# Mix stages of a hybrid layer kernel: projection moved to the end of a slot, counts behind the transposes, power of the variance ahead of all scatters

## The diff under test

All in `mix`. The pipeline gets one slot more of depth. On TensorE the slot becomes: transposes of batch u - 2, then counts and `up` of batch u - 3, gate, `down`, and the whole projection of batch u at the end. VectorE normalises batch u - 2 first, then adds the projection of batch u - 1 (made one slot ago) and takes its moments, and only then places batch u - 3. GpSimd makes the power of batch u - 1 ahead of all 16 scatters of batch u - 3. ScalarE copies the transposes before the two Silu. The waits for PSUM banks follow the new order.

```diff
             def slot(u, item):
-                if x := item(2):
-                    wait_apart(eng, C, M.index_ready, x.n + 1)
-                    scatter(x, range(0, HT))
-                if y := item(0):
+                if y := item(1):
                     norm.gpsimd(eng, C, y.n)
-                if x:
-                    scatter(x, range(HT, QT))
-
-            pipeline(eng, B, R, 3, slot)
+                if z := item(3):
+                    wait_apart(eng, C, M.index_ready, z.n + 1)
+                    scatter(z, range(QT))
+
+            pipeline(eng, B, R, 4, slot)
             for u in range(R):
                 eng.wait_ge(M.scattered[u], B // R * PICKS * 16)
 
@@ -977,48 +975,47 @@
                 eng.tensor_tensor(hid[:, m, :], act[:, m, :], p_3[m][:], ALU.mult).then_inc(hid_ready, 1)
 
             def slot(u, item):
-                if z := item(2):
+                if x := item(2):
+                    norm.applied(eng, C, lambda t: C.x[:, x.n, t, :], x.n, lambda t: h2[x.p][:, t, 0:D],
+                                 lambda: wait_apart(eng, C, M.scattered[x.p], x.turn * (PICKS * 16)), normed)
+                if y := item(1):
+                    residual(y, [p[:].rearrange("p t d -> p (t d)") for p in p_y], y_psum[y.p % 2], uses(y) + 1, x_done)
+                    wait_apart(eng, C, x_done, (y.n + 1) * 2)
+                    norm.moments(eng, C, lambda t: C.x[:, y.n, t, :], y.n)
+                if z := item(3):
                     chain = Chain(eng, placing, z.n * PLACE_STEPS)
                     place(eng, C, M, z.p, z.n, chain, z.turn * (PICKS * 16))
                     assert chain.n == PLACE_STEPS, chain.n
-                if x := item(1):
-                    norm.applied(eng, C, lambda t: C.x[:, x.n, t, :], x.n, lambda t: h2[x.p][:, t, 0:D],
-                                 lambda: wait_apart(eng, C, M.scattered[x.p], x.turn * (PICKS * 16)), normed)
-                if z:
                     gated(z, 0)
                     gated(z, 1)
-                if y := item(0):
-                    residual(y, [p[:].rearrange("p t d -> p (t d)") for p in p_y], y_psum[y.p % 2], uses(y) + 1, x_done)
-                    wait_apart(eng, C, x_done, (y.n + 1) * 2)
-                    norm.moments(eng, C, lambda t: C.x[:, y.n, t, :], y.n)
                 if x:
                     chain = Chain(eng, routing, x.n * ROUTE_STEPS)
                     probabilities(eng, C, M, x.n, chain)
-                if x:
                     chosen(eng, C, M, x.p, x.n, chain)
                     assert chain.n == ROUTE_STEPS, chain.n
                 if z:
                     residual(z, [p[:] for p in p_x], z_psum, z.n + 1, z_done)
 
-            pipeline(eng, B, R, 3, slot)
+            pipeline(eng, B, R, 4, slot)
 
         @block.scalar
         def _(eng):
             def slot(u, item):
-                if z := item(2):
+                if x := item(2):
+                    eng.wait_ge(h2t_psum, x.n + 1)
+                    wait(eng, up_psum, x.n * DK - DK)
+                    for k in range(DK):
+                        eng.activation(h2t[x.p % 2][:, k, :], p_x[k][:], ACT.Copy).then_inc(h2t_ready, 1)
+                if z := item(3):
                     for m in range(DK):
                         eng.wait_ge(up_psum, z.n * DK + (m + 1))
                         wait(eng, hid_ready, z.n * DK - DK + (m + 1))
                         eng.activation(act[:, m, :], p_1[m][:], ACT.Silu).then_inc(act_ready, 1)
-                if x := item(1):
-                    eng.wait_ge(h2t_psum, x.n + 1)
-                    wait(eng, up_psum, x.n * DK - DK)
-                    for k in range(DK):
-                        eng.activation(h2t[x.p % 2][:, k, :], p_x[k][:], ACT.Copy).then_inc(h2t_ready, 1)
+                if x:
                     eng.wait_ge(M.logit_ready, x.n + 1)
                     eng.activation(M.score[:, :, 0:E], M.score[:, :, 0:E], ACT.Exp).then_inc(M.exp_ready, 1)
 
-            pipeline(eng, B, R, 3, slot)
+            pipeline(eng, B, R, 4, slot)
 
         @block.tensor
         def _(eng):
@@ -1044,7 +1041,7 @@
 
             def turned(x):
                 eng.wait_ge(normed, x.n + 1)
-                wait(eng, hid_ready, x.n * DK)
+                wait(eng, z_done, x.n * 2 - 2)
                 for k in range(DK):
                     for t in range(QT):
                         ins = eng.transpose(p_x[k][:, t * P:(t + 1) * P], h2[x.p][:, t, k * P:(k + 1) * P], C.ident[:])
@@ -1059,9 +1056,11 @@
                                          start=(k == 0), stop=(k == DK - 1))
                 ins.then_inc(M.gate_psum, 1)
 
-            def up(x, m):
+            def up(x, m, following):
                 if m == 0:
                     wait(eng, hid_ready, x.n * DK - 1)
+                elif following:
+                    eng.wait_ge(h2t_ready, (following.n + 1) * DK)
                 else:
                     wait(eng, z_done, x.n * 2)
                 for p, w in ((p_1[m], C.sw1), (p_3[m], C.sw3)):
@@ -1092,22 +1091,20 @@
                 ins.then_inc(z_psum, 1)
 
             def slot(u, item):
-                if z := item(2):
-                    up(z, 0)
+                if x := item(2):
+                    turned(x)
+                if z := item(3):
                     counts(z)
-                    up(z, 1)
-                if y := item(0):
-                    projected(y, range(0, HT))
-                if x := item(1):
-                    turned(x)
-                if y:
-                    projected(y, range(HT, QT))
+                    up(z, 0, x)
+                    up(z, 1, x)
                 if x:
                     gate(x)
                 if z:
                     down(z)
-
-            pipeline(eng, B, R, 3, slot)
+                if w := item(0):
+                    projected(w, range(QT))
+
+            pipeline(eng, B, R, 4, slot)
```

More of the change, by code:

```diff
@@ L924, in slot @@
                     eng.dma_start(oT[y.p % 2][:], src).then_inc(oT_loaded[y.p % 2], 16)
-                if x := item(3):
+                if x := item(4):
                     wait_apart(eng, C, z_done, (x.n + 1) * 2)
                     eng.dma_start(T["xs"][0:TOKENS, :].rearrange("(b t p) d -> b p t d", t=QT, p=P)[x.n], C.x[:, x.n, :, :]).then_inc(x_stored, 16)
-            pipeline(eng, B, R, 3, slot)
+            pipeline(eng, B, R, 4, slot)
             for u in range(2):
```

## The program it belongs to

```python
x = x + attention(layernorm(x))        # its last product, o @ W_O, is the "projection" here
h = layernorm(x)                       # (x - mean) / sqrt(var + 1e-5)
scores = softmax(h @ wg.T)             # 32 experts in 8 groups; best 4 groups kept, then best 4 experts
pos = (cumsum(one_hot(idx)) * one_hot).sum(-1) - 1      # row of a token in its expert's list
buf_tok = full(...).at[dest].set(tok)                   # tokens are gathered by expert
z = silu(h @ sw1) * (h @ sw3) @ sw2    # shared expert
x = x + y_experts + z
```

## Baseline

| what | value |
|---|---|
| time, median of 3 (range) | 2788.42 us (2786.96 to 2797.18) |
| profiled execution: its own time / its span | 2798.21 us / 2796.6 us |
| busy share: PE, DVE, ACT, POOL | 86%, 56%, 48%, 46% |
| mix a: first projection to start of the last scatter | 500.9 to 715.6 us |
| mix b: first projection to start of the last scatter | 2035.2 to 2327.2 us |
| mix b, 2060 to 2270 us: PE, DVE, POOL busy of 210 us; PE clock | 186.96, 94.47, 93.98; 0.90 |
| mix a, 520 to 680 us: PE, DVE, POOL busy of 160 us; PE clock | 130.70, 108.70, 107.29; 0.88 |
| mix a, one slot on VectorE (L816 at 569.74 and again at 593.45 us) | 23.7 us |

### Profiler output for the unedited kernel

One profiled execution on the slowest core, in us unless ns is written; L12 is line 12 of the kernel. 1 busy time (PEld: TensorE's weight loads), 2 busy tenths in 40 slices (PEclk: granted clock), 3 DMA queues, 4 the chain that ended last, 5 costly groups with the idle time before them and its releaser, 6 DMA issues. The chain is left out here.

```text
span 2796.6 us, 49157 instructions
## 1 busy us (share of the span) xinstructions
PE 2417.8 (86%) x15468; PEld 1784.4 (64%) x15468; DVE 1554.6 (56%) x3654; ACT 1338.6 (48%) x3213; POOL 1283.9 (46%) x1353
## 2 busy tenths in 40 slices
PE   4799999688499999389999999999888884999993
PEld 2343333455499999366666666666566654999993
DVE  3678887566255555256665665655534452555551
ACT  1367777122255555246655565656501112565551
POOL 0100000377378888523333333333314463878885
PEclk8789999888799999689999999999989987999996
DMA  3123332243478787521111111111134434787775
GB/s 91 61 83 118 122 109 99 84 147 123 149 167 181 163 180 170 97 72 52 56 49 45 56 52 46 52 55 53 62 138 143 143 108 146 165 182 161 175 168 101
DMA packets 214983, 309.34 MB, mean 111 GB/s; under 512 B 19646, under 2 KB 170130, under 8 KB 214680
## 3 DMA queue, kind: packets, MB, share of 16 engines
q1 hardware_dynamic: 144872, 177.44, 20.3%
q0 software_dynamic: 69808, 127.64, 20.2%
q10 hardware_dynamic: 128, 2.10, 0.2%
HBM read 133.84 MB, written 157.19 MB: 104 GB/s over the span
## 5 line engine op out<-in xcount | busy, mean ns | idle before, releaser
L1532 POOL TENSOR_SCALAR hb_pr<-hb_pr,hb_rec 128x128 f32<-128x128 f32 (+3 forms) x512 | 262.5, 529 | 429.0 <-DVE hb_rec L1724 428.9
L1675 ACT ACTIVATE hb_pr<-hb_p_s,hb_nmax 128x128 f32<-128x128 f32 (+3 forms) x512 | 265.0, 524 | 222.6 <-DVE hb_nmax L1720 222.6
L1380 POOL DMA_INDIRECT token_rows<-ea_y,ea_token x160 | 262.9, 1643 | 89.7 <-issue 49.8
L1380 POOL DMA_INDIRECT token_rows<-eb_y,eb_token x160 | 260.0, 1625 | 89.0 <-issue 49.7
L1720 DVE TENSOR_REDUCE hb_nmax<-hb_p_s 128x2 f32<-128x256 f32 (+3 forms) x256 | 204.5, 820 | 12.4 <-PE hb_p_s L1598 6.2
L1611 PE MATMUL hb_p_t<-k_ident,hb_pr 128*128 128x128 f32 x1280 | 178.1, 278 | 28.2 <-POOL hb_pr L1532 20.7
L751 DVE TENSOR_REDUCE ha_nmax<-ha_p_s 128x1 f32<-128x512 f32 x256 | 174.9, 690 | 47.2 <-PE ha_p_s L613 40.3
L689 ACT ACTIVATE ha_pt<-ha_p_t 128x512 f32<-128x512 f32 x256 | 146.5, 598 | 85.8 <-PE ha_p_t L629 83.8
L1611 PEld LDWEIGHTS hb_p_t<-k_ident,hb_pr 128*128 128x128 f32 x1280 | 140.4, 141 | 70.5 <-issue 31.4
L558 POOL DMA_DIRECT2D expert_in<-ha_blank x32 | 28.1, 877 | 332.8 <-ACT ha_pt L689 322.2
L941 POOL DMA_INDIRECT expert_in<-mb_h,mb_index x128 | 127.4, 995 | 55.5 <-issue 37.2
(11 more groups left out here) (387 smaller groups left out, 6582.3 us busy)
## 6 DMA issues: line engine op xcount, KB each, us to landing
ea_w<-in_L_ffn_w SPq DMA_DIRECT2D x96, 256.0 KB
eb_w<-in_L_ffn_w SPq DMA_DIRECT2D x96, 256.0 KB
expert_in<-ha_blank POOLq DMA_DIRECT2D x32, 722.5 KB, 4.7
ea_xin<-expert_in SPq DMA_DIRECT2D x32, 722.5 KB
expert_in<-hb_blank POOLq DMA_DIRECT2D x32, 722.5 KB, 4.8
eb_xin<-expert_in SPq DMA_DIRECT2D x32, 722.5 KB
heads_b_out<-hb_o SPq DMA_DIRECT2D x64, 256.0 KB, 2.0
mb_oT<-heads_b_out SPq DMA_DIRECT2D x8, 2048.0 KB, 12.9
```

The source lines that it names most:

```text
L1380: eng.indirect_dma_start(T["xs"], bass.IndirectOffsetOnAxis(ap=token[x.p][:, i:i + 1], axis=0), y[x.p % 2][:, i, :], None, bounds_check=TO ...
L1532: ins = eng.tensor_scalar(pr[x.p % 2][:, h, part], pr[x.p % 2][:, h, part], rec[:, t, h:h + 1], 1.0, ALU.mult, ALU.mult)
L1675: ins = eng.activation(pr[x.p % 2][:, h, part], p_s[t % 2][:, h, 0:(t + 1) * P], ACT.Exp, bias=nmax[:, t, h:h + 1], accum_out=sums[:, t, h ...
```

## Forecast, written ahead of the run

TensorE was taken to pace mix b and GpSimd to be nearly the limit in mix a. 2788 less 31 (mix b) less 1 (mix a) gave 2756 us, 8 times in 10 between 2744 and 2773.

## On the chip

The edit saved 1.3% of the run time.

The changed kernel took 2752.14 us (median of 4 executions, 2750.83 to 2754.46), the kernel before 2788.71 us beside it. The ratio is 0.9865, 95% interval 0.9846 to 0.9883: 36.6 us less, 1.3%.

A forecast was written before the change was run, and what follows sets the result against it.

The forecast's parts named there:

- What bounds a slot of mix b: Mix b: TensorE sets the 33.8 us slot; idle waits of 1.51 and 2.08 us plus 2.9 us low clock all go.
- The slot's new length: Mix b: with the projection's 14 us covering routing and residual, a slot of about 28 us, five such slots.
- The allowance of some tenths for the gated product: Mix b slot: some tenths of a us kept back from the three losses' removal, for the gated product.
- its forecast of 31: Mix b: scatters end near 2297 us against 2328, so 31 us gained.
- What is given back at the end: Mix b's end: 48 scatters (62 us) plus 8 for residual, moments and places follow the last projection, ending near 2227.
- Mix a: Short projection, GpSimd nearly the limit: between 9 us faster and 6 slower, 1 faster likeliest.
- VectorE's round: Mix a: normalise, wait for transposes, up and gate, route, residual; about 21.7 us, containing TensorE's 3.5 us idle and low clock.
- three to five: Mix a: three to five us more until the first places.
- The way to the other side: Mix b's clock stays low for other reasons, mix a costs 15 us: about 2803 us; slower overall given 0.04.
- The step that missed: Mix b: projection at the slot's end lets counts, up and transposes find inputs ready; no separate size for the counts.

## Looking back

### Why the prediction was nearly right, and where it missed

Forecast were 2756 us, 31 us from mix b and 1 from mix a; measured were 2752.1. The main cause of the 36.6 us: in mix b, where TensorE sets the pace, every full slot went from 33.8 to 34.1 us down to 27.2, because the 14 us projection at the end of the slot now covers VectorE's routing and residual. Mix b fell from 292.0 to 255.9 us, 36.1 us, and a kernel with only mix b changed took 2756.0 us, 35.5 less than the kernel before beside it.

- **What bounds a slot of mix b.** The prediction named two idle waits of TensorE for VectorE (1.51 and 2.08 us) and 2.9 us of low clock behind them, all to go. They went: over the middle of the mix PE was busy for 130.00 of 130.00 us at clock 1.00, and the second half of `up` (the shared expert's first matmuls) took 3.60 us. That the clock's part is a cost of its own was shown apart: with 3.4 us of matmuls whose result nobody reads put into the waits of the kernel before, its second half of `up` fell from 6.5 to 3.7 us, the slot from 34.0 to 31.2 and the kernel from 2790.8 to 2775.9 us, with all waits in place. The two waits before were 1.51 and 2.08 us long with the counts' 0.3 us between them; no long wait is needed. The Trainium skill ("TensorE: Matmul & The Clock Gate", HAM oscillation) describes a kernel whose every burst of matmuls starts at half rate because it waits some 3 to 5 us for a DMA between bursts. The trace agrees that waits bring the low clock, with 6.50 against 3.60 us for the same eight matmuls; but here two shorter waits, for VectorE and not for a DMA, were enough.
- **The slot's new length** was the term that was mis-sized: about 28 us forecast, 27.2 measured. The allowance of some tenths for the gated product, which `down` waits for, was not needed (no idle time before `down` in a full slot), and the five slots give 4 of the 5 us by which mix b beat its forecast of 31.
- **What is given back at the end.** Forecast: with the places of a batch now behind residual and moments on VectorE, three batches of scatters and 8 us, 70 us in all, follow the last projection. Measured from its end (2212.9) to the last scatter's end (2281.5): 68.6 us; before, about 59. This step held, and it is why 45 us saved up to the last projection became 36.
- **Mix a.** Forecast: 1 us gained, since VectorE's round of about 21.7 us would hold TensorE's idle time of some 3.5 us and its slow `up`. Measured: 1.9 us gained, less than the 3 us by which the same mix a code differed between two profiles, so the match is partly luck. The wait was there, 3.76 us, but the low clock behind it was not hidden in the round: transposes and the first half of `up` took 1.97 and 5.68 us instead of 1.04 and 3.68, and the round was 23.6 us, as long as before (23.7). First projection to first places grew by 2.0 us, not by three to five. What the low clock costs mix a shows in the kernel before with its waits filled: its slots were 21.4 us, about what GpSimd's 16 scatters and one power take (an estimate from their rows: 16 x 1.28 + 1.04 = 21.5, where the prediction had 21.7), and mix a took 204.9 us. The changed kernel leaves these 8 us ungained.
- **The way to the other side** did not come: the clock in mix b could have stayed low for reasons other than the waits, and it went to 1.00; mix a's longer round and later places could have cost 15 us, and mix a took no longer.
- **The step that missed** is the one that took counts, `up` and transposes together as work that finds its inputs ready, and gave the place of the counts no price of its own. For a full slot of mix b that holds: with the counts between the halves of `up` it stayed at 27.2 us. At the pipeline's ends and in mix a the place has a price: with counts and power put back the kernel took 2769.5 us, with the power alone put back 2754.0, and of the 15.5 us between them 12 to 15 can be laid to the counts. So about a third of the 36.6 us needs that move. I expected less than 3 us of it even after I had seen both traces. The counts are 0.3 us of TensorE, but places and 16 scatters hang on them, and standing behind the first `up` they come 3.6 us later. The counts were not put back without the power; that the two add up is argued from the trace with both put back, where VectorE hardly waited for the power (0.3 and 0.7 us more in the two mixes).
- The third part, the power ahead of all scatters, was worth nothing. The 11.3 us that GpSimd idled before it in a slot of mix b were idle time of an engine with time to spare.

The depth by itself brought nothing either: with the projection one slot ahead but placed before the gate, a slot of mix b took 36.7 us and the kernel 2833.4 us (one execution). The new orders on VectorE and ScalarE, which are also part of the change, were not tested apart from it.

### What to carry to other kernels

Put the longest piece of work that depends on nothing of the slot where the pacing engine would otherwise wait for the other engines, and check in the timeline that its rows have no brackets left; where the piece is too short (mix a, 16 matmuls for a batch instead of 64), the wait comes back at another place, and the low clock with it. Count a short wait of TensorE with what follows it: here 3.6 us of waiting brought another 2.9 us, and in the kernel before filling the waits with matmuls whose result nobody reads won 0.5%. When moving a stage, price it by what hangs on its result in the slots where the pipeline fills and drains, not by its own length in a full slot.

### What the runs showed of the hardware

- Two idle waits of 1.51 and 2.08 us, with 0.3 us of small matmuls between them, were enough for the next eight matmuls to take 6.50 us instead of 3.60, at a granted clock of 0.90 over the slot; with 0.21 and 0.26 us idle they took 3.70, at a granted clock of 1.00. In mix a of the changed kernel one wait of 3.76 us did it too: the next transposes took 1.97 us instead of 1.04.
- A longer fill than the wait gives the same 3.60 us but costs its excess: 6.9 us of fill left the slot at 33.7 us, 3.4 us of fill made it 31.2.
- Stages with the same code differed by up to 14 us in their sum between kernels that differ only elsewhere (2280.5 to 2294.4 us), and seven executions of the kernel before spread by as much (13.7 us); those of the changed kernel spread by 3.6. What a change does is better read from its own stage than from the whole.
